# A graph network, linear attention and FP4 MLP block on one core: products brought forward into the aggregation, from five chunks to nine

## The diff under test

`EARLY` becomes 4 panels for chunk 0, 2 for each of chunks 1 to 8, and 0 for chunk 9. The number of early panels stays 20 (40 products with both halves), but they make 18 pieces in place of 10. All steps of a piece are now put in one group of the aggregation, in place of spreading single steps over the groups. The bias is added in the aggregation for all ten chunks. The loads of `phi_o` are seven of 2 panels in place of three of 4.

```diff
-BIASED = 6
-EARLY = [4, 4, 4, 4, 4] + [0] * (NC - 5)
+BIASED = NC
+EARLY = [4] + [2] * (NC - 2) + [0]
@@ aggregate
-    STEP_AT = [2 + (NG - 9) * i // len(STEPS) for i in range(len(STEPS))]
+    STEP_AT = [2 + (NG - 9) * p // len(PIECES) for p, _ in STEPS]
@@
-        phi_o = sb("phi_o", [P, 3, 4, C])
+        phi_o = sb("phi_o", [P, NC - 3, 2, C])
@@
-                    if g == GS + 14:
-                        for c in (2, 3, 4):
-                            sp.dma_start(phi_o[:, c - 2, :, :], k.phi_rows[0:4, :, C * c:C * c + C].rearrange("k p n -> p k n")).then_inc(s_phi_o, 16)
+                    if g == GS + 6:
+                        for c in range(2, NC - 1):
+                            sp.dma_start(phi_o[:, c - 2, :, :], k.phi_rows[0:2, :, C * c:C * c + C].rearrange("k p n -> p k n")).then_inc(s_phi_o, 16)
@@
-                            pe.wait_ge(s_phi_o, 48)
+                            pe.wait_ge(s_phi_o, 16 * (NC - 3))
```

## The program it belongs to

```python
xn  = layernorm(x)
gnn = segment_sum(alpha[..., None] * xl[src], dst) @ W_up       # alpha: softmax of the edge scores over dst
mix = (phi(q) @ blockdiag(phi(k).T @ v)) @ Wo + bo              # 16 heads of 64
x   = x + gnn + mix
x   = x + nvfp4_linear(silu(gate) * up, down_w, s_in_down)      # gate, up = nvfp4_linear(layernorm(x), ...)
```

## Baseline

| | before |
|---|---|
| time, median of 3 runs | 1092.26 us |
| the profiled execution: its own time, its span | 1090.72 us, 1089.0 us |
| mean granted TensorE clock | 0.953 |
| PE, DVE, ACT, POOL busy | 980.2, 858.3, 631.4, 392.5 us |
| software DMA queue (gathers, bias and pieces) | 55.84 MB, 22.4% of 16 engines' span |
| PE matmuls of the early products, L1707 | x80, 0.43 us apart in a row |
| PE matmuls of the products left, L2018 | x240 |
| ACT copy of a piece, L1748 | x10, 0.59 us each |

### Profiler output for the unedited kernel

One profiled execution on the slowest core, in us unless ns is written; L12 is line 12 of the kernel. 1 busy time (PEld: TensorE's weight loads), 2 busy tenths in 40 slices (PEclk: granted clock), 3 DMA queues, 4 the chain that ended last, 5 costly groups with the idle time before them and its releaser, 6 DMA issues. The chain is left out here.

```text
span 1089.0 us, 16649 instructions
## 1 busy us (share of the span) xinstructions
PE 980.2 (90%) x5063; PEld 799.4 (73%) x5063; DVE 858.3 (79%) x1435; ACT 631.4 (58%) x1405; POOL 392.5 (36%) x399
## 2 busy tenths in 40 slices
PE   2697889999999999999987799999999787999965
PEld 1675789999999999999983588888886343454432
DVE  5875568887888888888887889889864788778886
ACT  3274366665757576666654689888884333434331
POOL 0211777777777777777712000000000100000000
PEclk9699989999999999999997899999999998999986
DMA  9353689889888989998735698988883633333213
GB/s 241 55 193 109 194 257 278 277 242 282 264 281 270 288 284 291 282 279 285 232 104 197 195 279 256 295 277 249 276 221 132 149 96 76 93 88 91 58 29 57
DMA packets 108996, 220.66 MB, mean 203 GB/s; under 512 B 25332, under 2 KB 57677, under 8 KB 108801
## 3 DMA queue, kind: packets, MB, share of 16 engines
q1 hardware_dynamic: 88637, 158.44, 44.5%
q0 software_dynamic: 19920, 55.84, 22.4%
q10 hardware_dynamic: 356, 5.32, 1.5%
HBM read 157.60 MB, written 72.50 MB: 211 GB/s over the span
## 5 line engine op out<-in xcount | busy, mean ns | idle before, releaser
L997 POOL DMA_INDIRECT score_gath<-xl_rows,misc x324 | 341.5, 1054 | 103.1 <-issue 96.3
L1037 PE MATMUL score_ps_m<-x_hi,score_w_hi 128*128 128x416 f32 (+1 forms) x576 | 208.9, 363 | 2.0 <-DVE score_w_lo L1190 1.9
L1038 PE MATMUL score_ps_m<-x_lo,score_w_hi 128*128 128x416 f32 (+1 forms) x576 | 203.7, 354 | 0.0
L1039 PE MATMUL score_ps_m<-x_hi,score_w_lo 128*128 128x416 f32 (+1 forms) x576 | 203.5, 353 | 0.0
L1689 PE MATMUL ps_all<-agg_gath,agg_hot 128*125 128x256 f32 x648 | 181.2, 417 | 2.0 <-DVE agg_hot L1796 2.0
L1741 ACT ACTIVATE agg_gath<-agg_gath,prob 128x64 f32<-128x64 f32 x648 | 158.7, 338 | 9.8 <-DMA agg_gath<-edge_rows 9.5
L1169 DVE TENSOR_TENSOR score_zb<-score_gath,score_ps_x 128x1024 f32<-128x1024 f32 x81 | 98.8, 1220 | 72.3 <-PE score_ps_x L1020 62.4
L1689 PEld LDWEIGHTS ps_all<-agg_gath,agg_hot 128*125 128x125 f32 x648 | 99.9, 190 | 30.0 <-issue 22.3
L1691 PE MATMUL ps_all<-ext,agg_hot 128*125 128x18 f32 x324 | 117.7, 363 | 0.0
L2018 PE MATMUL ps_all<-mix_w,phi_c 128*125 128x512 f32 x240 | 108.0, 600 | 5.8 <-DVEq L2257 5.3
L1037 PEld LDWEIGHTS score_ps_m<-x_hi,score_w_hi 128*128 128x128 f32 x576 | 109.2, 190 | 4.1 <-issue 2.2
(11 more groups left out here) (327 smaller groups left out, 1609.6 us busy)
## 6 DMA issues: line engine op xcount, KB each, us to landing
edge_rows<-score_gath SPq DMA_DIRECT2D x81, 520.0 KB, 4.0
agg_gath<-edge_rows SPq DMA_DIRECT2D x81, 520.0 KB, 5.6
local_bc<-local_rows SPq DMA_DIRECT2D x40, 224.0 KB
score_gath<-xl_rows,misc POOLq DMA_INDIRECT x324, 4.8
xb_rows<-in_x ACTq DMA_DIRECT2D x1, 5000.0 KB, 18.6
phi_c<-phi_rows SPq DMA_DIRECT2D x10, 500.0 KB, 3.9
xb_rows<-in_L_mix_bo POOLq DMA_DIRECT2D x10, 500.0 KB, 8.6
x_bo<-xb_rows SPq DMA_DIRECT2D x10, 500.0 KB
```

The source lines that it names most:

```text
L997: nc.gpsimd.indirect_dma_start(out=gath[:, g % GS, q, :], out_offset=None, in_=xl_rows, in_offset=bass.IndirectOffsetOnAxis(ap=src_idx[:, ...
L1037: pe.matmul(acc, w_hi[:, i % 2, kk, :], x_hi[:, kk, cols], start=(kk == 0), stop=False)
L1038: pe.matmul(acc, w_hi[:, i % 2, kk, :], x_lo[:, kk, cols], start=False, stop=False)
L1039: mm = pe.matmul(acc, w_lo[:, i % 2, kk, :], x_hi[:, kk, cols], start=False, stop=(kk == KC - 1))
```

## On the chip

Slower: a run takes 0.86% more time than it did.

The changed kernel took 1103.20 us (median of 10 runs, 1099.51 to 1106.70) against 1093.39 us of the kernel before beside it (10 runs): a ratio of 1.0086, 95% interval 1.0071 to 1.0102. The profiled execution took 1102.44 us (span 1100.7 us), against 1090.72 us (span 1089.0 us) before.

The account below looks back on a forecast made before the run. The prediction took TensorE to bound the aggregation, with DMA close behind, and a 23.0 us loop through VectorE to hold the finish's later chunks. Aggregation +5 us and finish +1 us gave 1098 us, between 1089 and 1110.

Parts of the forecast that it names:

- the added 4 MB bring the DMA share from 0.9 to 0.99 and cost about 5 us: Aggregation: eight more stores and four bias additions on the software queue nearly fill the DMA engines; 5 us for the stage.
- part of those 5 us comes through ScalarE, which waits for a store with the scaling behind it: Aggregation: pieces come every 10 us, a store lands up to 13.0 us after issue, so ScalarE's next copy and edge-row scaling wait.
- chunk 1 +1.7 us, chunk 2 +3.4 us, of which the clock may give back 1.6 us: Finish: one added half delays chunk 1's first normalisation, both halves chunk 2's first hidden row; its slow first half may speed up.
- in chunks 3 and 4 TensorE waits for VectorE anyway: Finish: two more panels in each half, 3.43 us of TensorE each, fall into TensorE's waits at chunks 3 and 4.
- chunks 5 and 6 give 3.7 us together and the loop of 23.0 us through VectorE stays: Finish: chunks 5 to 8 each lose 3.43 us of TensorE, but VectorE's 20.1 us, turning and last product limit the gain.

## Looking back

### Why the prediction was right in its direction and wrong in its size

The forecast was 1098 us, slower by 6 us: 5 us for the aggregation and 1 us for the finish. The kernel came out slower, by 0.86%, 9.8 us between the medians, inside the range of 1089 to 1110 us. The term that was mis-sized is the finish: forecast at +1 us, it measured +5.5 us in the profiled execution and +4.5 us (ratio 1.0041) when only the finish was changed. The steps that failed in it are that chunks 7 and 8 keep their length, that chunk 4 pays nothing, and that the clock may give time back at chunk 2. Distances below are from the start of one chunk's residual (VectorE's addition of `x_bo`) to that of the next.

**The main cause.** The loss has two halves of like size. With only the aggregation changed the kernel takes 1.0055 of the time before, with only the finish changed 1.0041; the whole takes 1.0086. The aggregation's half is DMA traffic: with all instructions and waits kept, but only 16 of the 125 rows of each piece stored, so that the accumulated bytes of the stage fell from 9.5 MB to 5.6 MB, about the 5.5 MB of before, its length returned from 222.3 to 217.3 us and the kernel from 1.0086 to 1.0026. The finish's half is that chunks 1, 2 and 4 pay for their added products, while chunks 7 and 8 do not cash what they save: moving the turning of the quantised rows behind the last products in chunks 6 to 8 took these three chunks to 21.2 us each and the kernel to 1.0004, with the aggregation no faster for it (224.4 us).

**Step: the added 4 MB bring the DMA share from 0.9 to 0.99 and cost about 5 us.** Right. The share of two stretches went from 0.93 and 0.89 to 0.96 and 0.98, the median landing of the edge loads from 5.6 to 7.3 us, and the aggregation from 217.6 to 222.3 us. The Trainium skill, DMA: Bandwidth & Descriptors, section SWDGE vs HWDGE vs iDMA, says that descriptors made by software and by hardware feed different queues inside the same engines, which take turns between them. The trace agrees in so far as more stores and biases in GpSimd's queue lengthened the landing of loads that SyncE issues, 5.6 to 7.3 us; the taking of turns itself is seen in no run here.

**Step: part of those 5 us comes through ScalarE, which waits for a store with the scaling behind it.** Half right. The wait appeared, 12.2 us in eight waits, but it lies in ScalarE's slack: with two piece buffers it was gone and the kernel stayed at 1.0087, the aggregation at 221.1 us.

**Step: chunk 1 +1.7 us, chunk 2 +3.4 us, of which the clock may give back 1.6 us.** The first two were right: the distances grew by 1.71 and 3.54 us. The give-back did not come. TensorE's wait ahead of chunk 2 fell from 5.04 to 3.33 us, and its first half still ran slow, twelve matmuls in 7.11 us in place of 5.31 us.

**Step: in chunks 3 and 4 TensorE waits for VectorE anyway.** Right for chunk 3 (21.58 us both times), wrong for chunk 4, +1.33 us. Before, the gate products ahead of these projections ran slow too, 5.96 us, and TensorE's slack covered it. With 3.43 us more of projections behind them it no longer did: after a wait of 3.18 us the gates took 6.21 us, and the residual waited 1.59 us for TensorE. In the execution of a kernel with added products, whose sums nothing reads, in most of that wait, the gates took 3.67 us and the distance was 21.23 us, VectorE's own, so the added products and the low clock were both needed for the loss. Where the low clock is paid differs from one execution to the next: in three of the eight profiled executions with these projections and no such products, the first half of chunk 2 took 8.23 to 8.44 us, the gates only 5.08 to 5.18 us, and chunk 4 lost nothing (21.23 to 21.34 us) while chunk 2 took 26.3 to 26.5 us in place of 25.2. The two distances together are 47.5 to 47.8 us in all eight.

**Step: chunks 5 and 6 give 3.7 us together and the loop of 23.0 us through VectorE stays.** The first part was right, 1.84 and 1.97 us. The 23.0 us was misread: before, TensorE was busy without a gap in these chunks, 23.06 us of work in 23.06 us, and the loop through VectorE is 22.84 us where TensorE runs at full clock (chunk 6 of the changed kernel). So at full clock no more than 0.2 us of the 3.43 us a chunk was to be had. The loop stayed as a loop: the residual of a chunk waits for a product that stands behind the turning of the rows that VectorE quantises for some 20 us after the residual before. But it did not stay at 23.0 us: it went to 24.35 and 24.51 us, where the forecast had no change, 2.7 us in all. The work taken from TensorE became a wait ahead of the turning, 3.03 us in chunk 7 and 2.85 us in chunk 8. After it the granted clock was 0.54 and 0.53, and the last products (four matmuls), which stand on the loop, took 3.45 and 3.47 us instead of 1.93 us. The Trainium skill, TensorE: Matmul & The Clock Gate, section HAM oscillation — how this bites in real kernels, describes this for waits on DMA: a TensorE that waits between bursts is throttled, and the next burst starts cold. The trace agrees, here with waits on VectorE, at these two places and not in chunk 6, where the wait was 2.05 us. In the execution with such added products in the waits, the loop took 22.83 us in three chunks running.

**What the sum lost.** 1.71 + 3.54 + 1.33 - 1.84 - 1.97 + 1.29 + 1.44 is 5.5 us. The forecast held the first two and the fourth and fifth terms, 1.4 us by its own figures (1.7 + 3.4 - 3.7); left out were chunk 4 and the slower loop, 4.1 us together, both places where TensorE runs at the lower clock after a wait and has no slack behind it.

**What stays open.** The added products that nothing reads shortened the finish by 6.4 us in the one execution profiled (1.7 us of it at a place where nothing was added), but the median of six was only 0.1% under the changed kernel by the ratios. So the price of the low clock is shown in traces and not in the median, and why the other five executions did not keep the gain is not known. How the traffic's cost divides between the eight stores and the four biases isn't settled either: with the biases alone taken out the kernel measured 1.0075.

### What to carry to other kernels

Work taken from an engine is worth almost nothing while the order of its queue ties it into another engine's loop: ask what the next step waits for once the work is gone, and move that wait off the loop in the same change (here one constant, worth 0.8%). A stage that keeps its DMA engines 0.9 busy has little room for accumulating stores of partial sums (4 MB more cost 5 us here); two panels to a piece double the stores of four panels for the same products. When TensorE's work shrinks to less than the engine it waits for, price what follows the wait at the lower clock.

### What the runs showed of the hardware

- Seven profiled executions have the loop of chunks 7 and 8 with the turning inside it and nothing put into the waits. After TensorE's waits of 2.82 to 3.04 us there, four matmuls on the loop took 2.82 to 3.72 us in place of 1.93 us, all fourteen times. After the waits of 2.04 to 2.06 us in chunk 6 they took 1.93 or 1.94 us in six executions and 3.21 us in one (wait 2.04 us, granted clock 0.59).
- The fall is not certain after a longer wait either: behind the same wait of 3.32 to 3.34 us at chunk 2, twelve matmuls took 7.00 to 8.44 us in eight executions and 5.42 us in one, nearly the 5.31 us of full clock.
- The aggregation of one and the same stage took 221.0, 222.3, 224.3 and 224.4 us in four profiled executions of kernels that share it, and 217.6 and 219.6 us with the old stage: a single profile reads this stage to some 3 us only.
- Spreading the steps of a piece over the groups cost some 10 us (1.0183 in place of 1.0086), though it evens TensorE's work: a wait for a PSUM bank that stands in TensorE's in-order queue held all edge products behind it, 9.4 us in six waits.
